# Second LayerNorm of the rounds applied by VectorE, and the last four output norms split between ScalarE and VectorE

## The edit

VectorE now applies the second norm of the rounds: the step TAIL 0 leaves ScalarE's table, and a step MOE 12 (`ln_apply`) enters the seventh group of VectorE's, behind four turns passed. For the last four result tiles ScalarE applies chunks 0 and 1 and VectorE chunks 2 and 3 (`ln_half`); VectorE does its half of a tile after it has summed and measured the next one. The store waits for both halves.

```diff
@@ ACT_ROUND
-    ((MOE, 4, 2), (TAIL, 0, 3), (FRONT, 5, 0)),
+    ((MOE, 4, 2), (FRONT, 5, 0)),
@@ DVE_ROUND
-    ((FRONT, 5, 0), (MOE, 4, 2)),
+    ((FRONT, 5, 0), (MOE, 4, 2), (MOE, 12, 3)),
@@ store(u)
                 sp_.wait_ge(s_norm["ln4"], r + 1)
+                if u >= NT // NB:
+                    sp_.wait_ge(s_half, u - NT // NB + 1)
@@
+        LAG2 = 4
-        def ln_act(act, k, t, x):
+        def ln_act(act, k, t, x, n=CH):
             act.wait_ge(s_ln[k][2], 4 * (t + 1))
-            for c in range(CH):
+            for c in range(n):
+        def ln_apply(dve, k, t, x, lag):
+            (_, _, rstd), sh = stats[k][t % len(stats[k])], shift[k][t % len(stats[k])]
+            for _ in range(lag):
+                yield
+            dve.wait_ge(s_ln[k][2], 4 * (t + 1))
+            for c in range(CH):
+                ins = nc.vector.tensor_scalar(x[:, c, :], x[:, c, :], rstd[:, c:c + 1], sh[:, c:c + 1],
+                                              ALU.mult, ALU.add)
+            ins.then_inc(s_norm[k], 1)
+            yield
+        def ln_half(dve, t, x):
+            (_, _, rstd), sh = stats["ln4"][t % len(stats["ln4"])], shift["ln4"][t % len(stats["ln4"])]
+            dve.wait_ge(s_ln["ln4"][2], 4 * (t + 1))
+            for c in range(CH // 2, CH):
+                ins = nc.vector.tensor_scalar(x[:, c, :], x[:, c, :], rstd[:, c:c + 1], sh[:, c:c + 1],
+                                              ALU.mult, ALU.add)
+            ins.then_inc(s_half, 1)
@@ ScalarE, tail(t, b, k)
-                if k == 0:
-                    ln_act(act, "ln2", t, x2)
-                else:
+                if k == 1:
@@ ScalarE, the end
             for u in range(NT // NB, NT):
-                ln_act(act, "ln4", TURN[u], o_sb[TURN[u] % 4])
+                ln_act(act, "ln4", TURN[u], o_sb[TURN[u] % 4], CH // 2)
@@ VectorE, moe(t, b, k)
+                elif k == 12:
+                    yield from ln_apply(dve, "ln2", t, x2, LAG2)
@@ VectorE, the end
             for u in range(NT // NB, NT):
                 weave(finish(u))
+                if u > NT // NB:
+                    ln_half(dve, TURN[u - 1], o_sb[TURN[u - 1] % 4])
+            ln_half(dve, TURN[NT - 1], o_sb[TURN[NT - 1] % 4])
```

More of the change, by code:

```diff
@@ L368, in build_kernel @@
                     sem(f"s_{k}v"), sem(f"s_{k}r")) for k in ("ln1", "ln2", "ln4")}
+        s_half = sem("s_half")
         s_norm = {k: sem(f"s_{k}n") for k in ("ln1", "ln2", "ln4")}
```

## What the kernel has to compute

```python
def _layernorm(x, axis=-1, eps=1e-05):
    m = jnp.mean(x, axis=axis, keepdims=True)
    v = jnp.var(x, axis=axis, keepdims=True)
    return (x - m) / jnp.sqrt(v + eps)

x = L0_attn_x
x = _layernorm(x + _L0_attn_ref(x, ...))    # ln1: Mamba2 block (projection, conv, chunked scan)
x = _layernorm(x + _L0_ffn_ref(x, ...))     # ln2: 8 small experts, top 2
x = _layernorm(x + _L1_attn_ref(x, W_q))    # ln3: linear attention, q k v without softmax
x = _layernorm(x + _L1_ffn_ref(x, ...))     # ln4: 8 experts, top 2
```

## Where the time went without the edit

| quantity | value |
|---|---|
| median of 3 runs | 649.29 us (646.97 to 651.95) |
| profiled execution: its time, its span | 654.42 us, 652.7 us |
| PE, DVE, ACT, POOL busy over the span | 78%, 64%, 57%, 45% |
| PE, DVE, ACT, POOL busy in one round, 223 to 257 us | 31.02, 27.26, 20.46, 14.48 of 34.00 us |
| PE, DVE, ACT, POOL busy at the end, 630 to 653 us | 0.00, 9.79, 6.60, 9.04 of 23.00 us |
| waits of TensorE's transposes of x2 (L997) on the norm (L637) | 12.1 us in 6 waits |

### Profiler output for the unedited kernel

How to read it: one execution, slowest core, us unless ns; L and a number is a source line. 1 busy time by engine, 2 the same in 40 slices (tenths; PEclk the granted TensorE clock), 3 DMA queues, 4 the chain that set the end, 5 groups by cost and what they waited for, 6 DMA issues and landing times.

```text
span 652.7 us, 9115 instructions
## 1 busy us (share of the span) xinstructions
PE 509.4 (78%) x2615; PEld 407.5 (62%) x2615; DVE 417.5 (64%) x1183; ACT 370.5 (57%) x736; POOL 296.8 (45%) x366
## 2 busy tenths in 40 slices
PE   4775779898989898988567598899998988978300
PEld 2654567777777777877445476677886766766200
DVE  4829788888878787387432258867675667654214
ACT  4244646656666564345130455888887777976204
POOL 0223644353635443244776103877203784125745
PEclk9566988979888989669686799999999998989755
DMA  7033516060506050040111444588776898897532
GB/s 244 24 117 105 186 34 212 10 212 9 195 10 210 11 192 28 4 146 1 41 42 54 156 149 141 196 258 293 255 257 226 223 259 232 213 233 218 161 122 104
DMA packets 37632, 94.41 MB, mean 145 GB/s; under 512 B 9984, under 2 KB 10464, under 8 KB 36208
## 3 DMA queue, kind: packets, MB, share of 16 engines
q1 hardware_dynamic: 33488, 85.31, 41.8%
q0 software_dynamic: 4096, 8.53, 4.2%
HBM read 67.93 MB, written 32.95 MB: 155 GB/s over the span
## 4 chain that ended last, share of the span: by engine, by line
PE 47%; DVE 14%; POOL 13%; issue 8%; ACT 8%; DMA 8%; SPq 1%; DVEq 0%; ACTq 0%; POOLq 0%
PE ps L982 5%; PE ps L422 5%; PE ps L424 4%; PE ps L423 4%; DMA stage<-w_split 3%; PE ps L920 3%; PE ps L888 3%; POOL xs L1908 3%; POOL x_sorted L1889 2%; ACT x L637 2%; PE ps L1120 2%; PE ps L909 2%; POOL y_back L1896 2%; PE ps L1117 2%; DVE acc L1443 2%
## 5 line engine op out<-in xcount | busy, mean ns | idle before, releaser
L1889 POOL DMA_INDIRECT x_sorted<-x,pos x64 | 63.6, 993 | 21.4 <-issue 18.5
L1693 DVE TENSOR_TENSOR x_lo<-acc,x_hi 128x512 fp32r<-128x512 f32 x60 | 41.1, 687 | 45.3 <-ACT x_hi L1350 45.3
L422 PE MATMUL ps<-wst,stage 128*128 128x512 f32 x120 | 51.8, 432 | 13.6 <-DMA stage<-w_split 13.6
L1443 DVE SCALAR_TENSOR_TENSOR acc<-raw,convw_sb,acc 128x512 f32<-128x512 f32 x72 | 58.1, 809 | 6.5 <-ACT raw L1216 5.2
L637 ACT ACTIVATE x<-x,shiftln,rstdln 128x128 f32<-128x128 f32 x80 | 32.9, 488 | 36.7 <-POOL shiftln L631 36.7
L424 PE MATMUL ps<-wst,stage 128*128 128x512 f32 x120 | 48.6, 405 | 0.0
L423 PE MATMUL ps<-wst,stage 128*128 128x512 f32 x120 | 48.6, 405 | 0.0
L982 PE MATMUL ps<-Wu_sb,h 128*128 128x128 f32 x256 | 44.3, 326 | 2.7 <-DVE h L1557 2.7
L1346 ACT ACTIVATE acc<-ps,bsel 128x512 f32<-128x512 f32 x60 | 42.2, 703 | 6.9 <-PE ps L424 6.9
L982 PEld LDWEIGHTS ps<-Wu_sb,h 128*128 128x128 f32 x256 | 39.0, 231 | 7.0 <-DVE h L1557 3.5
L1896 POOL DMA_INDIRECT y_back<-xT_sb,dc x32 | 31.4, 982 | 25.4 <-DMA dc<-y_where 17.2
(11 more groups left out here) (282 smaller groups left out, 1548.4 us busy)
## 6 DMA issues: line engine op xcount, KB each, us to landing
stage<-w_split SPq DMA_DIRECT2D x60, 512.0 KB, 5.0
w_split<-wst SPq DMA_DIRECT2D x8, 1024.0 KB, 10.3
xg<-x_sorted SPq DMA_DIRECT2D x30, 264.0 KB, 4.2
x_sorted<-in_pad SPq DMA_DIRECT2D x6, 1056.0 KB, 8.5
rows<-decay_rows SPq DMA_DIRECT2D x8, 512.0 KB, 5.4
y_compact<-z SPq DMA_DIRECT2D x11, 256.0 KB
y_back<-z SPq DMA_DIRECT2D x9, 256.0 KB, 2.3
wraw<-in_w1T SPq DMA_DIRECT2D x8, 256.0 KB, 9.2
```

What stands on the lines that cost most here:

```text
L422: pe.matmul(dst, a_hi, b_hi, start=start, stop=False)
L1443: s_tap.inc(V.scalar_tensor_tensor(out=a, in0=raw[:, i, k:k + TILE], scalar=convw_sb[:, i, k:k + 1], in1=a, op0=ALU.mult, op1=ALU.add))
L1693: V.tensor_tensor(h1_lo[i], h1[i], h1_hi[i].bitcast(F32), ALU.subtract).then_inc(s_hlo, 1)
L1889: L.indirect_dma_start(xs_d[b][:, :], bass.IndirectOffsetOnAxis(ap=pos[b][:, k, c:c + 1], axis=0), x3[b][:, c, :], None).then_inc(s_scat, 16)
```

## A guess before measuring

The prediction took TensorE to carry most of the rounds' chain, with the second norm in it. It summed 649.3 + 1.0 (rounds) + 0.2 (last norm) = 650.5 us, range 646.0 to 655.5.

## Measured

The edit cost 0.72% of the run time.

| | before | after |
|---|---|---|
| median of 22 runs each, taken together | 649.61 us (645.21 to 655.70) | 654.69 us (649.59 to 661.42) |
| ratio, 95% interval | | 1.0072 (1.0049 to 1.0095) |
| profiled execution: its time, its span | 654.42, 652.7 us | 651.63, 649.9 us |
| DVE, ACT busy over the span | 417.5, 370.5 us | 428.2, 354.6 us |
| waits of TensorE's transposes of x2 on the norm | 12.1 us in 6 | 15.1 us in 6 |

The change makes the kernel slower by 0.72%: 0.0072 x 649.6 = 4.7 us, between 3.2 and 6.2. Every ratio is taken over the fast runs, those within 1.5% of the fastest of their kernel, and every median over all runs.

The account below looks back on a forecast made before the run.

Parts of the forecast that it names:

- four pieces on VectorE: Second norm in the rounds: four VectorE passes over 128 columns, estimated 0.6 to 0.9 us from 0.87 us as statistics.
- norm ends later, each of the middle tiles: In the rounds, behind the fifth router step: norm ends at 225.6 to 225.9, 0 to 0.3 us later than now.
- the same for all eight tiles: Rounds: the norm's later end was counted over eight tiles, about +1.0 us.
- rounds in all: Second norm's later end on VectorE, over eight tiles: about +1.0 us.
- last shift later, counted from the first sum of the last four tiles: Kernel's end: VectorE's wait for the first tile's shift and two half tiles bring the last shift about 1.1 us later.
- last norm's end, counted so: Kernel's end: ScalarE's last norm falls from 1.65 to about 0.8 us, so it ends some 0.2 us later.
- ScalarE gains nothing that counts: Rounds: the 1.64 us taken from ScalarE bring nothing, since its next copy waits for TensorE's transposes.
- way to a slower end: Rounds: pieces held like one router step, 1.1 us more in each of six, about 657 us; slower by over 1%: 0.10.
- way to a faster end: Rounds: pieces much shorter or reached before router steps, up to 2 us in each of six, about 638 us; faster: 0.08.

## Afterwards

### Why the prediction was right in its range and wrong in its sum

The prediction said that the norm on VectorE would end 0 to 0.3 us later in each round than on ScalarE, that the tail would end 0.2 us later, and that the sum, 650.5 us (range 646.0 to 655.5), was no change worth the name. Measured were 654.69 us against 649.61, a ratio of 1.0072 (1.0049 to 1.0095), 4.7 us slower. Range and direction held; the effect in the sum, 1.2 us, was four times too small. That the range held owes more to its width than to the working: 654.69 lies 0.8 us under its upper end, and the terms of the sum give only 1.2 us.

**The main cause.** The change put 1.11 us of passes into VectorE's order, behind the router steps, and two chains run through that place: the norm of one tile, which releases TensorE's transposes of it, and for a later tile VectorE's skip sum (the scan's output plus its scaled input), then GpSimd's gate product of it, which releases TensorE's output projection. Both end later, the norm's end costs the most of it, and six rounds pay. Counted from the copy of the router's logits on VectorE, the norm went from 10.2 to 10.6 us, since ScalarE's 1.64 us are gone but VectorE's 1.11 us come behind the router steps; the skip sum started at 10.5 instead of 9.5 us. TensorE's idle time ahead of the transposes grew from 2.31 to 2.79 us, by 3.0 us in six rounds. The product's 0.45 us to spare were used up, and in rounds at full clock TensorE waited another 0.26 us for it. A round takes 0.4 to 0.75 us more at the same granted clock (at 0.95 33.00 instead of 32.25 us; at 0.90 34.3 to 34.5 instead of 33.8 to 33.9). Six such rounds are 2.5 to 4.5 us. With the rounds' part of the change alone the kernel took 651.66 us, ratio 1.0037 (1.0004 to 1.0070); five of its rounds took 183.77 instead of 180.76 us at the same mean clock of 0.87, with TensorE idle for 19.37 instead of 16.25 us.

**Two runs show that VectorE's time counts, and not only the norm's end.** With the norm moved in front of the router steps, TensorE's transposes started 1.6 us earlier than before the change, and the kernel still took 652.56 us, ratio 1.0054, because TensorE then waited 2.06 us for the gate product. With every norm left on ScalarE and eight passes of the same form put at that place on VectorE, twice the change's load, read by nothing, the kernel took 661.52 us, ratio 1.0136 (1.0079 to 1.0194; the three runs that the ratio rests on took 654.06 to 658.62 us), while TensorE's wait on the norm stayed at 2.31 us. With four such passes the ratio was 1.0014 (0.9979 to 1.0048), not to be told from no change; the stretch from the transposes through the projection took 4.38 instead of 3.61 us at full clock, but only some rounds ran it so. Over the same five rounds TensorE was idle for 16.25 us before, 17.71 with the four passes, 18.91 with the change and 19.71 with the norm in front of the router steps.

Point by point:

| step of the prediction | forecast | measured |
|---|---|---|
| four pieces on VectorE | 0.6 to 0.9 us | 1.11 us |
| norm ends later, each of the middle tiles | 0 to 0.3 us | 0.45 to 0.6 us |
| the same for all eight tiles | yes | six; for the last two TensorE's step comes 0.4 and 0.54 us sooner after the shift |
| skip sum and gate product behind the pieces | not in the sum | 1.04 us later, 0.45 us to spare at full clock |
| rounds in all | +1.0 us | +2.5 to +4.5 us |
| last shift later, counted from the first sum of the last four tiles | 1.1 us (its terms, a wait of 0.6 and two halves of 0.4, add up to 1.4) | 0.9 us (13.6 instead of 12.7 us) |
| last norm's end, counted so | +0.2 us | +0.15 us |
| from the last norm to the end of the span | unchanged | 4.65 instead of 3.9 us |

The step that failed is the term of the rounds, +1.0 us, where they measured +2.5 to +4.5. Its size was off because the four pieces were priced like passes of statistics, 0.22 us apart and 0.6 to 0.9 us in all, where they come 0.26 us apart and take 1.11. And it looked only at the norm: it priced what VectorE's time does to the norm's end, and left out the skip sum and the gate product that stand behind the norm. The remark that ScalarE gains nothing that counts held in the middle rounds: its time over the span fell by 16 us, and its next copy now waits 1.54 us for TensorE's transposes.

The prediction's way to a slower end, pieces held as one router step was, is not in the change: the longest piece took 416 ns. It is real where the pieces are moved beside GpSimd's product: four took 2.06 and 2.48 us there. Its way to a faster end, the step reached ahead of the router steps and about 638 us, was tried and gave 652.56 us.

At the end of the kernel the forecast came out to 0.05 us up to the last norm, in part by luck: the terms behind its 1.1 us add up to 1.4, and 0.9 was measured. The 0.7 us behind the last norm are in all four traces with the split tail (4.6 to 4.7 us to the end of the span) and in none of the four without (3.9 us). With the tail's part alone (the last four norms split, those of the rounds on ScalarE as before) the ratio was 1.0010 (0.9974 to 1.0047). By the traces the tail is 0.85 of the 4.7 us; the interval alone would allow 3.1.

**What stays open.** Rounds of +2.5 to +4.5 us, the last two tiles' gain of 0.9 us and 0.9 us at the end come to 2.5 to 4.5 us, read from single executions. That overlaps the interval of the change, 3.2 to 6.2 us, but does not reach its 4.7. The mean granted clock over the 20 runs of the kernel after that its ratio rests on was 0.851, against 0.857 over 29 runs of the kernel before that were timed beside the experiments, at another time, and a round of the kernel after at 0.86 took 35.90 us. So the rest may be clock, but that the change lowers the clock is not shown: with the rounds' part alone, where the waits are the same, it was 0.860 over the 10 runs of its ratio. Nor is it known what makes the end of the span come 0.7 us later behind the split norms; the last store moves its bytes at the same distance from the norm in both kernels, 0.8 to 1.6 us behind it.

### What to carry to other kernels

Work moved from one engine to a fuller one is not paid for at its own consumer alone: list what stands behind it in the new engine's order, follow each of those to the next meeting of engines, and read how much time each has to spare there (here 0.45 us at full clock, for 1.1 us of new work). When taking a wait off one chain does not shorten the round, look for the wait that took its place. To measure what the load alone does, leave the old path in place and add passes that nothing reads, and double them where one dose is inside the noise.

### What the runs showed of the hardware

Four small VectorE passes took longer than one large one over as many columns. The four pieces of 128 columns took 1.11 us, 0.26 us apart, while one pass over 512 columns with three operands, another operation, took 0.74 us. The Trainium skill, page "VectorE: DVE Perf Modes", section "The TRN2 errata", says that passes with their source in SBUF pay a fixed extra time per instruction, and advises tiles of 512 elements or more; the trace agrees in kind. An estimate by that section's row for VectorE, 58 + 128/2 cycles at 0.96 GHz, would be 0.13 us for a piece, and with the fixed term of about 150 cycles that the same section reports as measured, 0.22 us; the measured 0.26 us decides.

A VectorE piece that started just behind GpSimd's gate product was held until the product's end. With the norm in front of the router steps, the product ran from 222.93 to 224.22 us and the four pieces started at 223.01; they took 2.06 instead of 1.11 us, and the longest piece of that kernel took 1323 ns where the median is 338 (instructions of line L653):

```profile
L653 DVE TENSOR_SCALAR x<-x,rstdln,shiftln x32: 333/338/1323, 120.4 to 362.7; 128x128 f32<-128x128 f32 x32
```

The Trainium skill, page "SBUF — State Buffer", section "Who interferes with whom", says that the pair of ports that VectorE and GpSimd share is an exclusive lock, which a two-port `tensor_scalar` takes, and that the later one is blocked for the other's whole instruction; the held piece agrees with it.

TensorE's granted clock behind the same wait is not always the same. In the kernel before, behind idle times of 2.31 us each, the stretch from the transposes of x2 to those of the gates ran in two rounds at a mean of 1.00 (2.4 GHz) in 3.61 us and in two at 0.67, between its two levels of 1.2 and 2.4 GHz, in 5.25 us. That 1.6 us is more than twice the effect of the change on a round, so rounds are only to be compared at the same granted clock.
